# Sample positions spread over the key partitions by DMA instead of by TensorE, hits by one VectorE comparison per head, gathers in four PSUM banks

## The chip, the cores and the metric

One Trainium2 chip, the program on one of its cores. The metric is the device time of the whole program in microseconds (us). A profiled execution gives the span from the first to the last instruction and the records of each engine: TensorE (PE, with its weight loads as PEld), VectorE (DVE), ScalarE (ACT), GpSimd (POOL), SyncE (SP, which issues the DMAs).

## The reference

Two decoder layers on x of 32 sequences x 128 positions x 128 channels, with a context of 32 x 77 x 128. Every sublayer is added to its input and layer-normalized:

- layer 0: causal self-attention with ALiBi-like bias (16 heads of 8), cross-attention on the context (16 heads), a mixture of 8 experts with the best 2 mixed (Gelu);
- layer 1: linear attention (elu + 1), **sampled cross-attention**, a feed-forward block with spiking units.

The sampled cross-attention is where the change lies. For each position and head it reads keys and values of the context at 5 fractional places:

```
off  = (q @ Wq.T + bq) @ Woff.T + boff                  # 5 offsets a head
loc  = mod(ramp + off + position, length)
ix   = ((loc / 76 * 2 - 1 + 1) * 77 - 1) / 2            # a fractional row
x0   = floor(ix);  w1 = ix - x0;  w0 = 1 - w1
sk   = 0.5 * (w0 * K[x0] + w1 * K[x0 + 1])              # 0 outside 0..76
sv   = 0.5 * (w0 * V[x0] + w1 * V[x0 + 1])
out  = softmax(q . sk / sqrt(8)) @ sv                   # over the 5 samples
```

## The kernel before, in words

**Tiling.** Eight groups of B = 4 sequences; T = 4 x 128 = 512 columns. The work of a group is cut in two halves: "x" is layer 0, "y" is layer 1. `run` walks every engine through the same list `ORDER`: first x of group 0 alone, then seven passes in which x of group n and y of group n - 1 are interleaved step by step, then y of group 7 alone. Each engine executes its own instructions strictly in this order and meets the others at semaphores. A pass begins with the x steps "load", "xT0", "prep1", then a1 0 to 21 (self-attention, two chunks of software pipeline for every bank), "kv2", "xT1", "prep2", a2 0 to 21 (cross-attention), "xT2", "gates" and m 0 to 17 (the experts). `schedule` (L131) says after which x step which y step stands.

**The order around the change.** The y steps "place" 0 to 3 (`sample_places`) compute the floor, the weights w01 and the sample positions u with VectorE while a1 13 to 19 run; "uT" turns u by TensorE transposes into rows. Then come 17 steps ("head", 0) to ("head", 16). In step ("head", h) the hits of head h are made and the gather of head h - 1 runs. Every four heads there are "score" and "mix" (softmax over the samples and the weighted sum, VectorE with one exponential on ScalarE).

**Hits and gather before.** u and u squared go to two half-precision tiles uT of 80 rows x 512 (8 heads x 5 samples, twice). For each of the 80 (head, sample) pairs j TensorE multiplies the constant `pick` by uT (`spread`, L571): row k of the result is 2 k u - u * u, so that ScalarE's Relu with the bias 1 - k * k (L780) gives exactly 1 where u equals key k and 0 elsewhere. For heads 2 to 14 one of the five is done by VectorE instead (L1283). The hit tile of 96 keys x 512 is the stationary operand of the gather (L577): 2 batches x 3 bf16 parts of the table per (head, sample, half), 60 matmuls of 32 columns a head, into banks 6 and 7. `hit` is a ring of 10 tiles; the spreads take banks 4 and 5 in turn.

```
L660  work = [(p, n) for p in range(2) for n in range(NS)]
      for n in range(NS):
          if h < H:
              spread(g, h * NS + n)
          if 1 <= h <= H:
              gather(g, h - 1, *work[2 * n])
              gather(g, h - 1, *work[2 * n + 1])
```

After the gather, `weight` (L1189, VectorE, two a head) multiplies the gathered rows by w01 and frees the bank; POOL adds the two neighbours (L905).

**Beside it on the same engines**, in a step of a2: TensorE multiplies masked keys by q (S, 308 columns), transposes the probabilities of four steps back (L492) and multiplies them with the values of five steps back (`pt,VM`); VectorE takes row maxima and subtracts them (L987, L988) and divides (L995, L996); ScalarE takes the exponential (L701) and empties the transposes (L690); POOL masks the keys (L852).

**Queues.** All DMAs are issued by SP in the order of the list: weights at the start, xin and ctxin at each "load", the result at "out" (L440).

## Time and profile before

| | |
|---|---|
| device time, three runs | 2050.6, 2053.29 (median), 2055.49 us |
| profiled execution | 2053.6 us, its span 2051.8 us |
| instructions in the span | 40248 |
| PE, PEld | 1768.9 us (86%), 1315.6 us (64%) |
| DVE | 1387.1 us (68%) |
| ACT | 1007.3 us (49%) |
| POOL | 632.3 us (31%) |
| mean granted TensorE clock | 0.928 of full speed |
| DMA | 17.71 MB, mean 9 GB/s |

A pass takes 242.3 us (SP issues the xin loads at 1151.70 + 0.94 and 1393.95 + 0.94 us), x of group 0 alone runs until about 180 us, and y of group 7 alone from 1878.6 us to the end. The busy share is the time with at least one instruction of the engine under way. The granted clock is 1.00 at 2.4 GHz and 0.50 at 1.2 GHz.

### The profile page before, as it was taken

To read this page: it belongs to the slowest core of one execution; us is meant where nothing else is said; L and a number is where in the kernel's file an instruction comes from. 1 tells how busy PE (TensorE), PEld (TensorE's weight loads), DVE (VectorE), ACT (ScalarE), POOL (GpSimd) and SP (SyncE) were. 2 spreads that over 40 slices of the span, in tenths; PEclk is the share of its full clock that TensorE was granted. 3 is DMA by queue.
4 is the path that set the end of the run, shared out by engine and by line. 5 is a ranking of instruction groups with operands and counts; after the bars stand their busy time and mean duration, and the time that the engine had idled before them with its cause. 6 is when DMAs were issued, how large, how long until landed. Compare 5 with 4: busy or idle time off the path is not lost. (4 is left out here: it accounts for less than half of the span.)

```text
span 2051.8 us, 40248 instructions
## 1 busy us (share of the span) xinstructions
PE 1768.9 (86%) x16160; PEld 1315.6 (64%) x16160; DVE 1387.1 (68%) x3215; ACT 1007.3 (49%) x1911; POOL 632.3 (31%) x915
## 2 busy tenths in 40 slices
PE   7889799997989879898899979999798987998583
PEld 4656667665767657666676657766576766766352
DVE  4534867677766877668675786767776687765465
ACT  4433466345663466434664346634566246643261
POOL 7303442054310733126320344205431073210020
PEclk9999999999999999999899999999999999999555
DMA  6000000000000000000000000000000000000000
GB/s 206 1 1 1 1 2 2 1 14 1 2 2 11 4 2 2 1 14 1 2 2 1 14 1 2 2 1 14 1 2 2 14 1 2 2 1 6 1 2 6
DMA packets 14623, 17.71 MB, mean 9 GB/s; under 512 B 1000, under 2 KB 11656, under 8 KB 14056
## 3 DMA queue, kind: packets, MB, share of 16 engines
q1 hardware_dynamic: 14440, 15.14, 2.4%
q8 instruction: 131, 2.15, 0.4%
q14 instruction: 52, 0.43, 0.1%
HBM read 13.04 MB, written 2.10 MB: 7 GB/s over the span
## 5 line engine op out<-in xcount | busy, mean ns | idle before, releaser
L780 ACT ACTIVATE hit<-ps,keys 96x512 bf16<-96x512 f32 x536 | 343.6, 680 | 110.9 <-PE ps L448 101.3
L448 PEld LDWEIGHTS ps<-tab,hit 96*128 96x128 bf16 x7680 | 297.6, 101 | 91.6 <-issue 31.4
L448 PE MATMUL ps<-uT,pick 96*96 96x512 f16 x640 | 287.0, 451 | 33.8 <-ACT hit L780 25.3
L905 POOL TENSOR_TENSOR scratch<-scratch 128x160 f32<-128x160 f32 x256 | 142.9, 560 | 496.7 <-DVE scratch L1189 496.7
L448 PE MATMUL ps<-tab,hit 96*128 96x32 bf16 x7680 | 295.6, 180 | 0.0
L448 PE MATMUL ps<-pt,VM 96*128 96x128 f32 (+1 forms) x2048 | 281.9, 284 | 10.2 <-issue 10.2
L448 PEld LDWEIGHTS ps<-pt,VM 96*128 96x128 f32 (+1 forms) x2048 | 259.6, 199 | 16.5 <-issue 14.4
L752 ACT ACTIVATE hT<-ps 128x512 f32<-128x512 f32 x256 | 151.2, 597 | 233.2 <-PE ps L448 233.1
L448 PE MATMUL ps<-xT,w_fc 128*128 128x512 f32 x512 | 245.9, 619 | 21.3 <-ACT hT L752 21.3
L448 PE MATMUL ps<-KM,qT 128*128 128x308 f32 (+1 forms) x512 | 230.8, 541 | 36.9 <-POOL KM L852 11.5
L842 POOL TENSOR_TENSOR vare<-mv,power 128x4 f32<-128x4 f32 x48 | 9.6, 201 | 773.2 <-DVE mv L959 773.2
L448 PEld LDWEIGHTS ps<-w_proj,hT 128*128 128x128 f32 x2048 | 235.9, 192 | 16.3 <-issue 16.2
L1189 DVE TENSOR_TENSOR scratch<-ps,w 128x320 f32<-128x320 f32 x256 | 124.4, 488 | 171.8 <-PE ps L448 171.2
L448 PE MATMUL ps<-w_proj,hT 128*128 128x128 f32 x2048 | 237.8, 275 | 0.0
L852 POOL TENSOR_TENSOR KM<-kT,early 128x512 f32<-128x512 f32 (+1 forms) x256 | 222.7, 880 | 15.0 <-PE ps L448 9.6
L701 ACT ACTIVATE Pq<-Pq 128x512 f32<-128x512 f32 (+1 forms) x256 | 139.4, 545 | 175.2 <-POOL Pq L879 159.2
L492 PEld LDWEIGHTS ps<-early,Pq 128*77 128x77 f32 (+1 forms) x1024 | 126.1, 148 | 140.0 <-ACT Pq L701 72.1
L492 PE MATMUL ps<-early,Pq 128*77 128x128 f32 (+1 forms) x1024 | 162.8, 283 | 55.5 <-ACT pt L690 41.1
L690 ACT COPY pt<-ps 128x512 f32<-128x512 f32 (+1 forms) x256 | 148.3, 579 | 123.5 <-PE ps L492 120.6
L448 PEld LDWEIGHTS ps<-xT,w_fc 128*128 128x128 f32 x512 | 88.3, 197 | 140.1 <-ACT hT L752 97.6
L879 POOL TENSOR_TENSOR Pq<-Pq,mx 128x512 f32<-128x512 f32 x128 | 139.0, 1086 | 116.8 <-DVE mx L984 116.6
L448 PEld LDWEIGHTS ps<-KM,qT 128*128 128x128 f32 x512 | 82.0, 196 | 71.4 <-issue 33.2
(162 smaller groups left out, 2378.6 us busy)
## 6 DMA issues: line engine op xcount, KB each, us to landing
xin<-in_x_dram SPq DMA_DIRECT2D x8, 256.0 KB, 3.4
w_fc<-in_L_ffn_fc_w_dram SPq DMA_DIRECT2D x1, 2048.0 KB, 21.7
out_dram<-xs SPq DMA_DIRECT2D x16, 128.0 KB, 1.8
late<-in_late_dram SPq DMA_DIRECT2D x1, 1453.0 KB, 11.4
ctxin<-in_ctx_dram SPq DMA_DIRECT2D x8, 154.0 KB
hT<-in_mask_BxS_if_dram SPq DMA_DIRECT2D x1, 1232.0 KB, 13.3
bias<-in_c_bias_dram SPq DMA_DIRECT2D x1, 1024.0 KB, 8.4
pick<-in_c_pick_dram SPq DMA_DIRECT2D x1, 720.0 KB, 17.1
```

Of the source, the lines that this page charges most:

```text
L448: return pe.matmul(o, lhsT, rhs, start=start, stop=stop)
L492: m = pe.transpose(ap(("PT", s, k))[0:nk, n * P:(n + 1) * P], Pq[:, k % 4, n, 0:nk], ident[:, :])
L690: act.copy(dst, ap(name) if src is None else src).then_inc(em(name), 1)
L701: act.activation(Pq[:, k % 4, :, 0:nk], Pq[:, k % 4, :, 0:nk], ACT.Exp).then_inc(probs.sem, 1)
L752: act.activation(hT[:, e % 2, c, :], ap(name), ACT.Gelu).then_inc(em(name), 1)
L780: act.activation(hit[:, j % NHIT, :], ap(("hit", j))[0:NKP, :], ACT.Relu, bias=hitbias[:, :]).then_inc(em(("hit", j)), 1)
L842: pool.tensor_tensor(vare[:, :], mv[:, :, 1], power[:, 1, :], ALU.add).then_inc(done.sem, 1)
L852: pool.tensor_tensor(KM[:, i % 4, :, 0:nk], spread_rows(kT[:, b * nk:(b + 1) * nk], HC), headmask[:, c * HC:(c + 1) * HC].unsqueeze(2).bro ...
L879: pool.tensor_tensor(Pq[:, k % 4, :, :], Pq[:, k % 4, :, :], mx[:, k % 4, :].unsqueeze(2).broadcast_to([P, HC, P]), ALU.subtract)\
L905: pool.tensor_tensor(kvs[:, h % HH, 2 * p:2 * p + 2, :, :].rearrange("q b n e -> q (b n) e"), gwt[:, k % 4, :, :, 0, :].rearrange("q b n e ...
L1189: dve.tensor_tensor(gwt[:, k % 4, :, :, :, :].rearrange("q t n s e -> q t (n s) e"), src, bc(w, 2 * E), ALU.mult).then_inc(em(name), 1)
```

## The change

- The positions u (clipped to -2 .. 78, now in bf16, one tile uT of 80 rows x 512) are stored by one DMA to a device memory tensor u_rows. The square and the centring are gone (two linked VectorE operations and half the transposes less).
- For each head one DMA reads its five rows of u_rows and writes them to each of 80 partitions (NR = 80 in place of 96 keys), into one of four places of the ring `hit`.
- One VectorE comparison per head, in place, turns the 80 x 2560 bf16 positions into hits: equal to the number of the partition (`keyrow`) or not. Spreads, `pick`, ScalarE's Relu and VectorE's single rows are gone.
- The gather of a head is one unbroken run of 60 matmuls after one wait; its products alternate between banks 4, 5 and 6, 7.
- The head steps are placed anew: one after "kv2" in place of two, at most one between two x steps.

```diff
-VN = 3
-VECTOR_ROW = range(2, H - 1)
+NR = 80
+RING_H = 4
-CHAIN = (55, 77)
+CHAIN = (55, 75)
...
-    for j in range(HS):
-        banks.product(("hit", j), 4 + j % 2)
     for h in range(H):
         for p in range(2):
-            banks.product(("G", h, p), 6 + p)
+            banks.product(("G", h, p), 4 + 2 * (h % 2) + p)
...
-        ("a1", 18): [("place", 3)], ("a1", 20): ["uT"], "kv2": [("head", 0), ("head", 1)], ("a2", 1): [("head", 2)],
-        ("a2", 2): [("head", 3)], ("a2", 3): [("head", 4)],
-        ("a2", 4): [("head", 5), ("score", 0), ("head", 6), ("mix", 0)], ("a2", 5): [("head", 7)],
-        ("a2", 8): [("head", 8)], ("a2", 11): [("head", 9)], ("a2", 12): [("score", 1)], ("a2", 13): [("head", 10)],
-        ("a2", 14): [("mix", 1)], ("a2", 15): [("head", 11)], ("a2", 17): [("head", 12), ("head", 13)],
-        ("a2", 18): [("score", 2)], ("a2", 19): [("mix", 2)], ("a2", 20): [("head", 14)], ("a2", LAST): [("head", 15)],
+        ("a1", 18): [("place", 3)], ("a1", 20): ["uT"], "kv2": [("head", 0)], ("a2", 1): [("head", 1)],
+        ("a2", 2): [("head", 2)], ("a2", 3): [("head", 3)], ("a2", 5): [("head", 4)], ("a2", 6): [("score", 0)],
+        ("a2", 7): [("head", 5)], ("a2", 8): [("head", 6), ("mix", 0)], ("a2", 9): [("head", 7)],
+        ("a2", 11): [("head", 8)], ("a2", 12): [("head", 9), ("score", 1)], ("a2", 13): [("head", 10)],
+        ("a2", 14): [("mix", 1)], ("a2", 15): [("head", 11)], ("a2", 16): [("head", 12)],
+        ("a2", 18): [("head", 13), ("score", 2)], ("a2", 19): [("mix", 2)], ("a2", 20): [("head", 14)],
+        ("a2", LAST): [("head", 15)],
...
+        uT = sb("uT", [HS, T], BF16)
+        hit = sb("hit", [NR, RING_H, NS, T], BF16)
+        u_rows = nc.dram_tensor("u_rows", [HS, T], BF16).ap()
...
             def second(g, step):
-                if step == "out":
+                if step == "uT":
+                    sp.wait_ge(em("uT"), product_read(g, "uT"))
+                    for k in range(RING_H):
+                        sp.wait_ge(rows_loaded[k].sem, rows_loaded[k].at(g, 0))
+                    sp.dma_start(u_rows, uT[:, :]).then_inc(u_stored.sem, 16)
+                    sp.wait_ge(u_stored.sem, u_stored.at(g, 16))
+                elif step[0] == "head" and step[1] < H:
+                    h = step[1]
+                    if h >= RING_H:
+                        sp.wait_ge(wr(("G", h - RING_H, 1)), product_done(g, ("G", h - RING_H, 1)))
+                    rows = u_rows[h * NS:(h + 1) * NS, :].unsqueeze(0).broadcast_to([NR, NS, T])
+                    sp.dma_start(hit[:, h % RING_H, :, :], rows).then_inc(rows_loaded[h % RING_H].sem, 16)
+                elif step == "out":
...
             def gather(g, h, p, n):
-                j = h * NS + n
                 name = ("G", h, p)
-                pe.wait_ge(em(("hit", j)), product_read(g, ("hit", j)))
                 if n == 0:
+                    pe.wait_ge(hit_ready.sem, hit_ready.at(g, h + 1))
                     pe.wait_ge(em(name), bank_free(g, name))
...
-                        m = mm(ap(name)[:, o:o + 4 * E], hit[:, j % NHIT, b * P:(b + 1) * P],
-                               tab[:, b, part, h, :], start=(part == 0), stop=(part == 2))
+                        m = mm(ap(name)[:, o:o + 4 * E], hit[:, h % RING_H, n, b * P:(b + 1) * P],
+                               tab[0:NR, b, part, h, :], start=(part == 0), stop=(part == 2))
...
-                    for n in range(NS):
-                        if h < H:
-                            spread(g, h * NS + n)
-                        if 1 <= h <= H:
-                            gather(g, h - 1, *work[2 * n])
-                            gather(g, h - 1, *work[2 * n + 1])
+                    if h >= 1:
+                        for p in range(2):
+                            for n in range(NS):
+                                gather(g, h - 1, p, n)
...
                 elif step[0] == "head":
                     h = step[1]
-                    if 1 <= h <= H:
+                    if h < H:
+                        k = h % RING_H
+                        dve.wait_ge(rows_loaded[k].sem, rows_loaded[k].at(g, 16 * (h // RING_H + 1)))
+                        rows = hit[:, k, :, :]
+                        dve.tensor_scalar(rows, rows, keyrow[0:NR, 0:1], None, ALU.is_equal)\
+                           .then_inc(hit_ready.sem, 1)
+                    if h >= 1:
                         weight(g, h - 1, 0)
...
                         weight(g, h - 1, 1)
```

## Rows read from the trace of the kernel before

**Rows 1.** The page: busy time of the engines, share of the span.

```profile
span 2051.8 us, 40248 instructions
PE 1768.9 (86%) x16160; PEld 1315.6 (64%) x16160; DVE 1387.1 (68%) x3215; ACT 1007.3 (49%) x1911; POOL 632.3 (31%) x915
```

**Rows 2.** The page: groups of hits, spreads, weighting; busy us, mean ns, idle before.

```profile
L780 ACT ACTIVATE hit<-ps,keys 96x512 bf16<-96x512 f32 x536 | 343.6, 680 | 110.9 <-PE ps L448 101.3
...
L448 PE MATMUL ps<-uT,pick 96*96 96x512 f16 x640 | 287.0, 451 | 33.8 <-ACT hit L780 25.3
...
L1189 DVE TENSOR_TENSOR scratch<-ps,w 128x320 f32<-128x320 f32 x256 | 124.4, 488 | 171.8 <-PE ps L448 171.2
```

**Rows 3.** Windows: length, PE, PEld, DVE, ACT, POOL, clock, DMA; the last is L1283 alone.

```profile
1482.00:1557.00 75.00, 70.28 (x1035) 57.40 (x1034) 54.83 (x112) 51.93 (x104) 25.45 (x43) 0.98 0.01 2
...
1934.00:2007.00 73.00, 65.48 (x1040) 42.12 (x1040) 39.67 (x82) 46.12 (x71) 18.36 (x32) 0.50 0.01 2
...
1482.00:1557.00 75.00, 8.92 (x12) 0.98 0.01 2
```

**Rows 4.** Timeline of VectorE, sixth pass: start us, length us.

```profile
1473.77 1.12 DVE L966 TENSOR_SCALAR xs<-xb,mv,rs 128x128 f32<-128x128 f32 x4 [1.41 <-POOL rs L844]
...
1482.01 0.48 DVE L987 TENSOR_REDUCE mx<-ps 128x4 f32<-128x308 f32 x1 [3.27 <-PE ps L448]
...
1557.26 0.95 DVE L995 RECIPROCAL rden<-pv 128x128 f32<-128x128 f32 x1
```

**Rows 5.** Timeline of PE, sixth pass: one head step of a2.

```profile
1485.22 0.77 PE L448 MATMUL ps<-KM,qT 128*128 128x308 f32 x2
...
1488.17 0.42 PE L448 MATMUL ps<-uT,pick 96*96 96x512 f16 x1
1488.42 0.46 PE L448 MATMUL ps<-tab,hit 96*128 96x32 bf16 x12
1488.73 0.77 PE L448 MATMUL ps<-KM,qT 128*128 128x308 f32 x2
```

**Rows 6.** Timeline of PE and VectorE, y of group 7 alone.

```profile
1934.62 1.06 PE L448 MATMUL ps<-uT,pick 96*96 96x512 f16 x2 [0.87 <-ACT uT L690]
...
2003.66 2.17 PE L448 MATMUL ps<-tab,hit 96*128 96x32 bf16 x72
...
2007.00 0.83 DVE L1198 TENSOR_TENSOR scratch<-scratch,q 128x640 f32<-128x640 f32 x1 [0.64 <-POOL scratch L905]
...
2012.76 1.12 PE L662 MATMUL ps<-early,o 128*128 128x128 f32 x4 [6.93 <-DVE o L1214]
```

**Rows 7.** VectorE's instructions by line: duration ns min/median/max, first and last start.

```profile
L1129 DVE TENSOR_SCALAR scratch<-scratch x64: 319/327/328, 236.3 to 1930.9; 128x320 f32<-128x320 f32 x64
L1129 DVE TENSOR_SCALAR scratch<-scratch,late x8: 386/386/388, 235.3 to 1919.7; 128x320 f32<-128x320 f32 x8
...
L1227 DVE TENSOR_SCALAR scratch<-scratch x8: 426/427/428, 398.2 to 2035.0; 128x512 f32<-128x512 f32 x8
...
L996 DVE TENSOR_TENSOR oT<-pv,rden x64: 291/293/1506, 38.0 to 1800.6; 128x128 f32<-128x128 f32 x64
```

**Rows 8.** Timeline of VectorE and PE, fourth pass, at the same place as rows 4.

```profile
986.94 1.12 DVE L966 TENSOR_SCALAR xs<-xb,mv,rs 128x128 f32<-128x128 f32 x4 [1.41 <-POOL rs L844]
...
991.71 1.09 PE L453 MATMUL ps<-early,xs 128*128 128x128 f32 x4
...
997.67 0.48 DVE L987 TENSOR_REDUCE mx<-ps 128x4 f32<-128x308 f32 x1 [5.27 <-PE ps L448]
```

**Rows 9.** A window of the fourth pass; columns as in rows 3.

```profile
990.00:1000.00 10.00, 8.64 (x69) 4.72 (x66) 1.94 (x4) 3.92 (x8) 5.83 (x11) 0.50 0.01 2
```

**Rows 10.** The page: DMA issues, KB each, us from issue to landing.

```profile
xin<-in_x_dram SPq DMA_DIRECT2D x8, 256.0 KB, 3.4
...
out_dram<-xs SPq DMA_DIRECT2D x16, 128.0 KB, 1.8
...
rows<-in_rows_dram SPq DMA_DIRECT2D x1, 552.5 KB, 5.6
```

More of the change, by code:

```diff
@@ L268, in decoder @@
         bias1 = sb("bias1", [P, H, P])
-        pick = sb("pick", [NKP, HHS, NKP], F16)
         qscale1 = sb("qscale1", [P, 1])
@@ L384, in decoder @@
         uu_ready = signal("samples_ready", 1)
+        u_stored = signal("sample_rows_stored", 16)
+        rows_loaded = [signal(f"sample_rows_spread{k}", 16 * H // RING_H) for k in range(RING_H)]
+        hit_ready = signal("hits_ready", H)
         kvs_ready = signal("sampled_keys_values_ready", 2 * H)
@@ L410, in load_late @@
                 load(keys[:, :], a["keys"], w2_loaded, 1)
-                load(pick[:, :, :], a["c_pick"], w2_loaded, 1)
                 load(w3_fc[:, :, :], a["L0_ffn_fc_w"].rearrange("e d f -> d e f"), w2_loaded, 1)
@@ L569, in first @@
                     m.then_inc(wr(("expert", e)), 1)
-            def spread(g, j):
-                pe.wait_ge(em(("hit", j)), bank_free(g, ("hit", j)))
-                mm(ap(("hit", j))[0:NKP, :], pick[:, j % HHS, :], uT[:, j // HHS, :]).then_inc(wr(("hit", j)), 1)
             def gather(g, h, p, n):
-                j = h * NS + n
                 name = ("G", h, p)
-                pe.wait_ge(em(("hit", j)), product_read(g, ("hit", j)))
                 if n == 0:
+                    pe.wait_ge(hit_ready.sem, hit_ready.at(g, h + 1))
                     pe.wait_ge(em(name), bank_free(g, name))
@@ L638, in second @@
                     pe.wait_ge(uu_ready.sem, uu_ready.at(g, 1))
-                    for half in range(2):
-                        pe.wait_ge(em(("uT", half)), bank_free(g, ("uT", half)))
-                        for b in range(B):
-                            m = pe.transpose(ap(("uT", half))[0:2 * HHS, b * P:(b + 1) * P], uu[:, b, half, :],
-                                             ident[:, :])
-                        m.then_inc(wr(("uT", half)), 1)
+                    pe.wait_ge(em("uT"), bank_free(g, "uT"))
+                    for b in range(B):
+                        m = pe.transpose(ap("uT")[0:HS, b * P:(b + 1) * P], uu[:, b, :], ident[:, :])
+                    m.then_inc(wr("uT"), 1)
                 elif step[0] == "head":
@@ L771, in second @@
                 elif step == "uT":
-                    for half in range(2):
-                        take(g, ("uT", half), uT[0:2 * HHS, half, :], ap(("uT", half))[0:2 * HHS, :])
-                elif step[0] == "head":
-                    h = step[1]
-                    for n in range(NS):
-                        j = h * NS + n
-                        if h < H and not (n == VN and h in VECTOR_ROW):
-                            act.wait_ge(wr(("hit", j)), product_done(g, ("hit", j)))
-                            act.activation(hit[:, j % NHIT, :], ap(("hit", j))[0:NKP, :], ACT.Relu,
-                                           bias=hitbias[:, :]).then_inc(em(("hit", j)), 1)
+                    take(g, "uT", uT[:, :], ap("uT")[0:HS, :])
                 elif step[0] == "mix":
@@ L1172, in sample_places @@
                     ts(w01[:, :, :, 0], w01[:, :, :, 1], -1.0, ALU.mult, 1.0, ALU.add)
-                    ts(ia, idd, -2.0, ALU.max, float(NKEY + 1), ALU.min)
-                    halves = ia.rearrange("p b (s j) -> p b s j", s=2)
-                    ts(uu[:, :, :, 0:HHS], halves, float(NCTR), ALU.subtract)
-                    dve.tensor_tensor(uu[:, :, :, HHS:2 * HHS], uu[:, :, :, 0:HHS], uu[:, :, :, 0:HHS], ALU.mult)\
+                    dve.tensor_scalar(uu[:, :, :], idd, -2.0, float(NKEY + 1), ALU.max, ALU.min)\
                        .then_inc(uu_ready.sem, 1)
@@ L1315, in constants @@
     key = np.arange(NKP) - 1 - NCTR
-    pick = np.zeros((NKP, HHS, NKP), np.float16)
-    for j in range(HHS):
-        pick[j, j, :] = 2 * key
-        pick[HHS + j, j, :] = -1
     head = np.arange(D) // E
@@ L1326, in constants @@
         "token": q[:, None].copy(),
-        "pick": pick,
-        "hitbias": (1.0 - key.astype(np.float32) ** 2)[:, None].copy(),
+        "keyrow": (key.astype(np.float32) + NCTR)[:, None].copy(),
         "iskey": np.stack([(key >= -NCTR) & (key < NKEY - NCTR), np.arange(NKP) < NKEY], 1).astype(np.float32),
@@ L1364, in layout @@
     arrays["w5_offT"] = np.ascontiguousarray(given["L1_xattn_Woff"].T)
-    arrays["c_bias1"], arrays["c_pick"] = const["bias1"], const["pick"]
+    arrays["c_bias1"] = const["bias1"]
     return arrays
```

29 lines of the change are left out of this document (8 added, 21 removed).

## Prediction

> **What bounds the kernel now.** I read the busy shares first: TensorE is busy 86% of the span, VectorE 68%, ScalarE 49% [rows 1]. The groups of instructions say what the change touches: 640 spreads hold TensorE 287.0 us, and ScalarE's 536 hits take 343.6 us [rows 2]. A share is a mean over stages, so the windows come next. In the a2 stage of a pass (the reader should see that it lasts 75.25 us, from the first row maxima to the last division of attention [rows 4]) TensorE is busy 70.3 of 75 us and VectorE 54.8 [rows 3]; the heads sit almost wholly in that stage. VectorE's waits there are for TensorE: 171.2 us over the run in front of the weighting of gathered rows [rows 2]. So TensorE's order bounds a2. The timeline of one head step shows its make-up: from one S product to the next 3.51 us, of which a spread takes 0.25 and twelve gather matmuls 0.31 us, five times, so 2.9 us a head [rows 5]. The last y half stands alone and is bound by TensorE too, at a clock of 0.50: its 16 heads and four score/mix pairs run from 1934.62 to 2012.76, 78.1 us [rows 3, 6].
>
> **What the change does to TensorE.** A head loses five spreads, 5 x 0.25 = 1.25 us, and keeps 60 gather matmuls. Twelve take 0.31 us [rows 5], so 60 take 1.6; at the low clock 72 take 2.17 us [rows 6], so 60 take 1.8. The a2 window holds 12 whole heads and part of a thirteenth now (12.8 x 2.9 = 37 us). It will hold about 14 gathers, since none stands before a2 any more: 14 x 1.6 = 22.4. TensorE goes from 70.3 to 56 us.
>
> **VectorE gets 16 comparisons of 80 x 2560 bf16 a pass.** No row shows 16-bit data in and out, so I bound one. A one-input operation on SBUF takes 327 ns for 320 columns and 427 for 512, the last one a comparison: 0.52 ns a column, and a scalar read per partition adds 59 ns (386 for 327) [rows 7]. Out of PSUM it is twice that per column: 743 ns for 512 with such a scalar, against 488 for 320 without [rows 2, 3], 1.02 ns. By columns on SBUF, a comparison costs 386 + 2240 x 0.52 = 1.55 us. At PSUM's rate it costs 386 + 2560 x 1.02 - 320 x 0.52 = 2.8 us. By bytes, 2560 bf16 values are 1280 f32 columns: 386 + 960 x 0.52 = 0.89 us. I take 0.89, because the rows show a rate that follows where the data streams from, not the arithmetic, and both ends stay in play. The Trainium skill (VectorE: DVE Perf Modes, The perf-mode tier table) has tensor_scalar on bf16 in SBUF at four elements a cycle and f32 at two; no row here shows the former, and by it the price would be the one by bytes.
>
> In the window 12 of VectorE's own hit rows go (8.9 us [rows 3]), 13 comparisons come (11.5) and two weightings more (1.0): 54.8 becomes 58.4 us. Comparison and POOL can also meet: a two-input operation of 293 ns has taken up to 1506 [rows 7], and POOL is busy 34% of a2 [rows 3]. I add 0.34 x half of that 1.2 us, 0.2 each: 2.6, giving 61 us. TensorE alone as bound reached 94% (70.3 of 75); with 61 and 56 us on two engines that wait for each other twice per step I take 89%: 61 / 0.89 = 68.5 us. A pass gains 75.25 - 68.5 = 6.7 us in a2, seven passes 47 us. At 94% it would be 64.9 (gain 73 in all), at 81% nothing is left.
>
> **Between the halves (LN1).** Heads 0 and 1 now stand on TensorE ahead of the transposes of xs. From xs (1473.77) to the first maxima it takes 8.24 us [rows 4]. With nothing ahead, the transposes start 1.15 us after that row. But TensorE then idles in front of them, as in the fourth pass, where the clock read 0.50 and transposes to maxima took 997.67 - 991.71 = 5.96 us [rows 8, 9]. I take 1.15 + 5.96 = 7.1: 1.1 us gained in six passes, and 3.6 in the fourth, where 10.7 us passed from xs (986.94) to the maxima [rows 8]. Sum 10 us; at full clock it would be over 20.
>
> **DMA and what waits behind it.** SP now waits for uT, stores it (128 KB landed in 1.8 us, this is 80 KB), waits for that, and issues the rows, 400 KB each. Bounds: 256 KB landed in 3.4 us, a broadcast of 552.5 KB in 5.6 [rows 10]; I take 4.5, plus 0.5 us for each issue. uT to row 0 is 7.3 us. By the order of steps uT is made before xs, and VectorE has no other work between xs and the maxima, 7.1 us later by the estimate above, so most of the 7.3 and the first comparison are hidden. Later rows are issued when the gather four heads back ends, at least three steps ahead of use, over 7 us. Behind SP's waits stand only the result and the next load, both needed after the last head. POOL's queue has no new instruction. ScalarE loses 67 hits a pass, at nothing beyond what is counted, for TensorE's waits for it lie inside the 75.25. Two chained VectorE operations less, four transposes less and the `pick` load: nothing (beside a1 and the start), at most 1 us a pass.
>
> **The last y half.** Nothing hides there. Rows 0 land 7.3 us after uT; half the transposes, one copy of two and two VectorE operations less give 2 back, so some 5 us later than the spreads began (1934.62), 1939.7. A comparison (0.9) and half a gather (0.9) follow. Then a head costs the larger of VectorE's 0.9 + 2 x 0.49 [rows 2] = 1.9, TensorE's 1.8, and the ring of four, (0.5 + 4.5 + 0.9 + 1.8) / 4 = 1.9; say 2.0, and 16 of them 32 us. Four score/mix pairs at 5.8 (2007.00 to 2012.76 [rows 6]) less waits, 5.4: 21.6. It ends near 1995 to 1997 in place of 2012.76: 16 us gained.
>
> **Sum** against the profiled execution's 2053.6 us (span 2051.8 [rows 1] and 1.8 around; the median of the runs is 0.3 lower): 2053.6 - 47 - 10 - 16 = 1980. With the sharing of the two engines between 81% and 94% and LN1 at its bounds: 1945 to 2027.
>
> **Rivals.**
> - *TensorE's cut goes through whole.* VectorE's 20 idle us absorb the comparisons, a2 runs at 94%, LN1 at full clock: 2053.6 - 73 - 20 - 20 = about 1940. For it: VectorE's idle time is all waiting for TensorE [rows 2]. Against: 61 against 56 us.
> - *The comparison goes by columns, 1.55 us.* 13 x 0.66 = 8.6 us more, (61 + 8.6) / 0.92 = 75.7: a2 gains nothing, the last half 5, LN1 10: about 2038. Each further 0.1 us costs 11.
> - *The other side: the comparison goes at PSUM's rate, 2.8 us.* VectorE is the bound of every head step: 26 us more a pass, so from 2038 another 1.25 x 110, about 2175. It decides from some 1.7 us a comparison. Against: the SBUF rows [rows 7].
> - *The clock.* The last y half held 0.50 although TensorE was busy 65 of 73 us with spreads and gathers [rows 3]; a2 reads 0.98 with f32 products between them. If a2 fell to 0.50, its 34 us of attention would double: 68 + 14 x 1.8 = 93 us of TensorE, up to 2200; one or two steps cost 2 us a pass. Shorter gathers thin out what is not f32, which speaks against it; a colder start speaks for it.
> - *POOL and the comparison lock each other out.* A 1506 ns record for a 293 ns operation with POOL at work [rows 7] shows the wait. If each comparison pays 0.6 instead of 0.2, a pass loses 5.7 us: about 2020. The skill (SBUF — State Buffer, Who interferes with whom) says that a two-port VectorE mode and a GpSimd instruction take an exclusive lock, for the whole instruction; that would put it on both engines, and the trace agrees as far as two-input operations go.
> - *The rows land late* (8 us): the ring becomes 2.8 us a head; only the last half pays, 13 us: 1993.
>
> **Chances.** Forecast 0.52, whole cut 0.10, by columns 0.09, lock 0.07, late rows 0.05 (all faster), nothing gained 0.03, PSUM's rate 0.07, clock 0.07. So faster 0.83, same 0.03, slower 0.14, where within 0.2% (4 us) counts as the same; that is about what a measurement of this kernel can tell. The range 1930 to 2042 leaves out both slow cases and parts of others, some 0.2.
>
> **What would show it.** The comparison's mean near 0.89 us; VectorE's busy time in a2 near TensorE's; a2 near 68 us; no ScalarE wait in front of TensorE; clock 0.50 around the first S products; a pass at 234 us in place of 242; waits of VectorE for the row DMAs only in the last half. I am wrong if the comparison reads 1.5 us or more, if a2's clock falls, or if VectorE waits for rows inside the passes.

## The result and the profile after

The changed kernel takes 1964.96 us (median of 4 runs, 1952.85 to 1969.83) against 2054.19 us: ratio 0.9556, 95% interval 0.9532 to 0.9579. It is faster by 4.4%. Its profiled execution took 1952.85 us, 12 below the median, so its stages are read against the profiled execution of before (2053.6 us); a likely reason why its own runs differ by 17 us is given at `e9_warm2`.

First the page of the changed kernel: the engines, the comparison and the weighting as groups (busy us, mean ns, idle before), and the row transfers (KB, us to landing).

```profile
span 1951.0 us, 38505 instructions
...
PE 1589.1 (81%) x15488; PEld 1231.8 (63%) x15488; DVE 1406.8 (72%) x3223; ACT 668.6 (34%) x1367; POOL 641.3 (33%) x914
...
L1175 DVE TENSOR_TENSOR scratch<-ps,w 128x320 f32<-128x320 f32 x256 | 117.1, 482 | 44.9 <-PE ps L459 44.6
...
L1268 DVE TENSOR_SCALAR hit<-hit,keys 80x2560 bf16<-80x2560 bf16 x128 | 121.5, 949 | 9.0 <-DMA hit<-u_rows 8.9
...
hit<-u_rows SPq DMA_DIRECT2D x128, 400.0 KB, 3.5
```

TensorE lost 180 us of busy time and ScalarE 339; VectorE gained only 20 [rows 1]. VectorE's wait in front of the weighting fell from 171.8 to 44.9 us [rows 2]: TensorE no longer holds it. All of VectorE's waiting for row transfers is 8.9 us, and the last timeline below shows that it lies in the last half.

The windows of the second attention, fifth and second overlapped pass, and of the last y half (length, PE, PEld, DVE, ACT, POOL, granted clock):

```profile
1193.00:1255.00 62.00, 55.66 (x1068) 50.76 (x1066) 56.25 (x115) 21.76 (x54) 24.59 (x42) 0.95 0.25 82
500.00:566.00 66.00, 58.85 (x1069) 53.51 (x1068) 56.49 (x115) 21.66 (x54) 24.59 (x42) 0.90 0.25 77
...
1858.00:1908.00 50.00, 27.82 (x960) 26.92 (x960) 44.17 (x87) 0.81 (x3) 22.61 (x32) 0.50 0.43 123
```

These answer to [rows 3]. TensorE had 70 of 75 us; now both engines have 55 to 57 of 62, and VectorE is ahead by a hair. The second window has the same instructions and the same VectorE time, but a clock of 0.90, and its stage takes 3.3 us longer. In the last half TensorE is no longer the busy one: 27.8 of 50 us, VectorE 44.2.

VectorE's timeline in the fifth pass, the stretch of [rows 4]:

```profile
1185.63 1.93 DVE L955 TENSOR_SCALAR xs<-xb,mv,rs 128x128 f32<-128x128 f32 x4 [1.42 <-POOL rs L833]
1187.48 0.95 DVE L1268 TENSOR_SCALAR hit<-hit,keys 80x2560 bf16<-80x2560 bf16 x1
1192.79 0.48 DVE L976 TENSOR_REDUCE mx<-ps 128x4 f32<-128x308 f32 x1 [4.36 <-PE ps L459]
...
1255.29 0.95 DVE L984 RECIPROCAL rden<-pv 128x128 f32<-128x128 f32 x1
```

From xs to the first maxima 7.16 us, from there to the last division 62.50. Read like this, with the means over the seven passes that have both halves (us), and the last y half as the time from the last gate copy to the sum behind y5:

```
stage                        before   after
xs to first maxima (LN1)       8.59    7.67
second attention (a2)         75.14   64.13   (62.5 in three passes, 64.0 in one, 65.8 in three)
last division to gate (LN2)   11.68   11.77
last gate copy to y5's sum   205.43  183.30
```

The span lost 100.8 us: 8.0 up to the gate copy of the first overlapped pass, 70.7 in the six after it (353.76 to 1811.29 before, 345.78 to 1732.65 after: 231.1 us a pass in place of 242.9), 22.1 behind the last.

TensorE in the fifth pass, the stretch that answers to [rows 5]:

```profile
1197.80 0.77 PE L459 MATMUL ps<-KM,qT 128*128 128x308 f32 x2
1198.41 1.66 PE L459 MATMUL ps<-tab,hit 80*128 80x32 bf16 x60
1199.91 0.77 PE L459 MATMUL ps<-KM,qT 128*128 128x308 f32 x2
```

From S to S it is 2.11 us in place of 3.51: the 60 gathers stand in one run, 1.5 us from their start to the next S.

Last, the start of the last half, all engines (start, length):

```profile
1852.90 0.58 ACT L688 CAST uT<-ps 80x512 bf16<-80x512 f32 x1 [15.52 <-PE ps L646]
1853.51 0.33 SPq L440 DMA_DIRECT2D u_rows<-uT  x1
1855.16 6.58 SPq L447 DMA_DIRECT2D hit<-u_rows  x5
1858.67 0.88 DVE L1268 TENSOR_SCALAR hit<-hit,keys 80x2560 bf16<-80x2560 bf16 x1 [6.94 <-DMA hit<-u_rows]
1859.65 1.76 PE L459 MATMUL ps<-tab,hit 80*128 80x32 bf16 x60 [6.79 <-issue]
1861.53 0.88 DVE L1268 TENSOR_SCALAR hit<-hit,keys 80x2560 bf16<-80x2560 bf16 x1 [1.98 <-DMA hit<-u_rows]
```

The two waits for rows, 6.94 and 1.98 us, are the whole 8.9 of the page. From the store's issue to the first comparison it is 5.2 us: 1.65 for the store and its wait, 3.5 for the first rows. From the end of the last position operation (1851.73) to the transposes of the sampled output (1911.99) the last half takes 60.3 us; in the kernel before it took 81.0 (from 1931.77 to the 2012.76 of [rows 6]).

### The profile page after: what moved, and what is told of

The parts are those of the page before. It is cut to its first block and busy times, and to the rows that moved or that the text cites. A ratio compares the mean times of both kernels' runs of the same rounds, so it can differ in the third digit from the quotient of the medians.

```text
span 1951.0 us, 38505 instructions
## 1 busy us (share of the span) xinstructions
PE 1589.1 (81%) x15488; PEld 1231.8 (63%) x15488; DVE 1406.8 (72%) x3223; ACT 668.6 (34%) x1367; POOL 641.3 (33%) x914
## 5 line engine op out<-in xcount | busy, mean ns | idle before, releaser
L459 PE MATMUL ps<-KM,qT 128*128 128x308 f32 (+1 forms) x512 | 244.0, 569 | 64.3 <-DVE Pq L977 37.2
L459 PE MATMUL ps<-pt,VM 96*128 96x128 f32 (+1 forms) x2048 | 290.5, 290 | 4.1 <-issue 4.1
L459 PEld LDWEIGHTS ps<-pt,VM 96*128 96x128 f32 (+1 forms) x2048 | 268.2, 205 | 7.6 <-issue 5.5
L459 PEld LDWEIGHTS ps<-tab,hit 80*128 80x128 bf16 x7680 | 215.0, 98 | 39.8 <-DVE hit L1268 22.5
L459 PE MATMUL ps<-tab,hit 80*128 80x32 bf16 x7680 | 216.6, 180 | 27.6 <-DVE hit L1268 20.3
L841 POOL TENSOR_TENSOR KM<-kT,early 128x512 f32<-128x512 f32 (+1 forms) x256 | 227.3, 897 | 16.8 <-PE ps L459 10.6
L503 PEld LDWEIGHTS ps<-early,Pq 128*77 128x77 f32 (+1 forms) x1024 | 128.6, 150 | 138.7 <-ACT Pq L699 70.7
L459 PEld LDWEIGHTS ps<-KM,qT 128*128 128x128 f32 x512 | 86.7, 206 | 107.2 <-issue 65.3
L1175 DVE TENSOR_TENSOR scratch<-ps,w 128x320 f32<-128x320 f32 x256 | 117.1, 482 | 44.9 <-PE ps L459 44.6
L1078 DVE SCALAR_TENSOR_TENSOR xb<-ps,gw,xb 128x128 f32<-128x128 f32 x224 | 63.0, 344 | 95.0 <-PE ps L459 94.8
L1268 DVE TENSOR_SCALAR hit<-hit,keys 80x2560 bf16<-80x2560 bf16 x128 | 121.5, 949 | 9.0 <-DMA hit<-u_rows 8.9
```

Source lines behind the costliest of these rows:

```text
L459: return pe.matmul(o, lhsT, rhs, start=start, stop=stop)
L503: m = pe.transpose(ap(("PT", s, k))[0:nk, n * P:(n + 1) * P], Pq[:, k % 4, n, 0:nk], ident[:, :])
L841: pool.tensor_tensor(KM[:, i % 4, :, 0:nk], spread_rows(kT[:, b * nk:(b + 1) * nk], HC), headmask[:, c * HC:(c + 1) * HC].unsqueeze(2).bro ...
L1078: m = dve.scalar_tensor_tensor(out=ys[:, b, :], in0=ap(name)[:, b * P:(b + 1) * P], scalar=gw[:, b, e:e + 1], in1=(ys if e else xs)[:, b, ...
L1175: dve.tensor_tensor(gwt[:, k % 4, :, :, :, :].rearrange("q t n s e -> q t (n s) e"), src, bc(w, 2 * E), ALU.mult).then_inc(em(name), 1)
L1268: dve.tensor_scalar(rows, rows, keyrow[0:NR, 0:1], None, ALU.is_equal)\
```

## The experiments

Medians in us, the ratio to the kernel before with its 95% interval, and stage means as in the table above.

```
kernel          us       ratio, interval           LN1   a2     LN2    last
after           1964.96  0.9556 (0.9532-0.9579)    7.67  64.13  11.77  183.3
e1_twice        2045.57  0.9962 (0.9949-0.9975)    7.66  73.16  13.39  197.7
e2_short        1929.36  0.9397 (0.9382-0.9413)    7.59  60.86  11.29  179.8
e3_two_banks    1971.65  0.9598 (0.9582-0.9615)    7.76  65.13  12.13  184.5
e4_spreads      2048.02  0.9977 (0.9957-0.9996)    6.96  74.83  12.15  205.2
e6_old_order    1981.99  0.9653 (0.9638-0.9667)    9.58  65.12  11.47  182.5
e7_warm         1942.78  0.9463 (0.9448-0.9477)    6.27  62.99  11.72  182.3
e8_act          1998.38  0.9722 (0.9704-0.9740)    7.74  69.65  11.82  184.1
e9_warm2        1933.11  0.9417 (0.9403-0.9431)    5.96  61.97  11.82  183.2
e10_warm_all    1927.75  0.9377 (0.9362-0.9393)    6.01  62.90  10.85  187.6
e11_head16      1932.29  0.9406 (0.9392-0.9420)    6.34  61.97  11.08  183.6
e12_act_warm    1980.04  0.9630 (0.9609-0.9650)    6.16  68.53  11.82  184.3
e13_act_spaced  1983.89  0.9658 (0.9642-0.9674)    7.73  67.88  11.83  183.9
```

### Is VectorE the bound now? Twice the work, and a fifth of the comparison

```diff
+                        link(g, dve.tensor_scalar(rows, rows, 0.0, None, ALU.add))
                         dve.tensor_scalar(rows, rows, keyrow[0:NR, 0:1], None, ALU.is_equal)\
```

> VectorE goes over each head's rows twice: ahead of the comparison it adds 0.0 to them, the same shape and type (0.88 us each, 16 in a pass, 128 in all), with one wait on itself behind it. Theory A, VectorE now sets the pace of the second attention (busy 56.3 of 62 to 66 us): the 13 of them that lie in it cost 0.9 each, 11 to 12 us in each of the seven passes that overlap, and 14 in the last half: 80 + 14, so some 2050 to 2065, and the second attention goes from 64 to about 75 us. Rival B, TensorE sets it (55 to 59 us busy at the granted clock), and VectorE's 6 to 9 idle us take up most of it: 3 to 5 us a pass, 14 in the last half, 1990 to 2015. Rival C, neither does, the order of waits does, with slack on both: under 2 us a pass, 1965 to 1985.

It came to 2045.57, 81 us above the changed kernel; a2 rose by 9.0 us to 73.2 and the last half by 14.4. The second pass over the rows took 0.92 us in the mean. VectorE by line in that kernel (ns, min/median/max):

```profile
L1268 DVE TENSOR_SCALAR hit<-hit x128: 810/816/1223, 263.8 to 1996.5; 80x2560 bf16<-80x2560 bf16 x128
L1269 DVE TENSOR_SCALAR hit<-hit,keys x128: 881/882/3194, 264.8 to 1997.5; 80x2560 bf16<-80x2560 bf16 x128
```

13 x 0.92 = 11.9 us of work made 9.0 us of time in a2: three quarters. VectorE's busy time in the stage rose by 10.9 us, as neighbours overlap. Part of the 9.0 goes with TensorE's clock, which reads 0.78 to 0.91 over the single stages here and 0.90 to 0.95 in the changed kernel. Theory A said all of the work and its range begins 4 us too high; B and C are out.

```diff
-                        rows = hit[:, k, :, :]
+                        rows = hit[:, k, 0:1, :]
```

> The comparison covers one of the five samples of a head, 512 columns in place of 2560; the other four are left out, so their rows go into the gathers as they came. About 0.2 to 0.25 us in place of 0.88, so VectorE has 8 us less in each second attention and 10 less in the last half. Theory A (VectorE first, TensorE close behind with 55 to 59 us busy): the attention falls by 3 to 5 us until TensorE holds it, the last half by 8 to 10: 1920 to 1935. Rival B (TensorE already sets it): under 1 us a pass, 8 to 10 in the last half, 1948 to 1958. Rival A' (VectorE alone, TensorE far from it): the whole 8 us a pass, 1895 to 1905.

1929.36, inside A's range, but by another sum. The comparison of 512 columns took 344 ns in place of 878:

```profile
L1268 DVE TENSOR_SCALAR hit<-hit,keys x128: 339/344/2836, 260.7 to 1877.7; 80x512 bf16<-80x512 bf16 x128
```

and the window of its fifth second attention reads

```profile
1182.00:1243.00 61.00, 55.38 (x1068) 50.59 (x1067) 50.12 (x116) 21.74 (x54) 24.63 (x42) 0.95 0.27 83
```

VectorE has 6 us less, TensorE the same 55.4, and the stage takes 60.86 in every pass, 3.3 us less than the changed kernel's mean: 1.6 us against its passes of 62.5 at the same clock of 0.95, and 1.6 because its longer passes no longer occur. The last half gained 3.5 and not 8 to 10: there the gathers of one head take TensorE 1.76 us at its low clock, about what the head took before (1.69). So more VectorE work costs three quarters of itself, and 6 us less bring half of themselves, or a quarter at an equal clock. The change has brought the two engines level. That a further gain needs both is the reading of these two runs; none lightened both.

### The banks, and the spreads put back as dead work

```diff
-            banks.product(("G", h, p), 4 + 2 * (h % 2) + p)
+            banks.product(("G", h, p), 6 + p)
```

> The gathers of a head use banks 6 and 7 alone, as in the kernel before; all else is as in the changed kernel. If the banks are a minor part: 0 to 1 us a pass, and in the last half, where TensorE must now wait for the weights of the head ahead, 3 to 8 us: 1968 to 1980. If the four banks are a main source of the gain: 4 us a pass or more and 10 in the last half, over 2000. If they bring nothing: 1963 to 1967.

1971.65, 0.4% above the changed kernel (ratios 0.9598 and 0.9556; the intervals, 0.9582 to 0.9615 and 0.9532 to 0.9579, only just do not meet). The banks are the minor part. Of the 1.0 us that a2 lost in the mean, 0.3 to 0.4 stand between passes of the same kind (62.8 to 62.5, 66.2 to 65.8); for the rest, four passes and not three are of the long kind and only one is of the short. The last half lost 1.2 us only: VectorE is the busy engine there (44.2 of 50 us), and TensorE's wait for a bank seems to hide beside it.

```diff
...
+                    work = [(p, n) for p in range(2) for n in range(NS)]
+                    for n in range(NS):
+                        if h < H:
+                            mm(ps[0:96, 4 + (h * NS + n) % 2, :], tab[:, 0, 0, 0:3, :], tab[:, 1, 0, :, :])
+                        if h >= 1:
+                            gather(g, h - 1, *work[2 * n])
+                            gather(g, h - 1, *work[2 * n + 1])
```

> Two banks for the gathers as in e3_two_banks, and TensorE does the spreads' work again without a use: five dead matmuls a head, 96 by 512 in bf16, into banks 4 and 5, each ahead of two gathers as before. They cost 0.25 us each at the full clock, 65 of them in a second attention 16 us. Theory A, the gain came from the spreads that left TensorE: TensorE has 71 to 75 us again, the attention takes 74 to 76, so 10 to 12 us a pass, and the last half gets 15 to 22 back: 85 to 105 us above e3_two_banks, near 2055 to 2075. Rival B, the gain came from ScalarE and the waits between engines at the hits: then dead spreads, which wait for nothing, fit in part: under 50 us above e3_two_banks, below 2025.

2048.02, 76 us above `e3_two_banks`: below A's 85 to 105, far from B's 50. A window of its second attention:

```profile
1236.00:1311.00 75.00, 71.19 (x1139) 58.02 (x1138) 57.32 (x116) 21.66 (x54) 24.79 (x42) 0.98 0.22 68
```

The reader should set it beside the first row of [rows 3]: TensorE is busy 71.2 of 75 us here and 70.3 there, VectorE 57.3 and 54.8, ScalarE 21.7 and 51.9, and the stage lasts 74.83 us here and 75.14 there. With the spreads on TensorE the stage lasts the same whether ScalarE or VectorE makes the hits: TensorE's 640 spreads, not the hits, were what the kernel before paid for. (The run keeps the comparisons on VectorE, the new places and the relieved ScalarE together; whether these cancel each other it can't tell.) Against `e3_two_banks` a2 rose by 9.7 us a pass, just under A's 10 to 12, the last half by 20.7, and LN1 fell by 0.8: in two passes its clock read 0.93 and it took 5.96 us. That gives back 6 us of the 9 that are missing to A's 85.

### The places of the heads

```diff
-"kv2": [("head", 0)], ("a2", 1): [("head", 1)], ("a2", 2): [("head", 2)], ("a2", 3): [("head", 3)], ...
+"kv2": [("head", 0), ("head", 1)], ("a2", 1): [("head", 2)], ("a2", 2): [("head", 3)], ("a2", 3): [("head", 4)],
+("a2", 4): [("head", 5), ("score", 0), ("head", 6), ("mix", 0)], ("a2", 5): [("head", 7)], ...
```

> The changed kernel with the places of heads, scores and mixes of the kernel before: two heads ahead of the second layer norm, heads 5 and 6 with score 0 and mix 0 in one chunk step. If the places are minor, as VectorE's total work is the same (56 of 62 to 66 us busy): 0 to 3 us a pass, 1965 to 1988. If they carry a main part of the gain: 5 us a pass or more, 2000 and up. If the old ones are as good or better: 1955 to 1965.

1981.99, within the first case. 17 us, of which LN1 makes the larger part: 9.58 against 7.67 us, 13 in seven passes, and a2 another 7 (65.12 against 64.13). Of the moved steps only head step 1 stands in LN1; it puts gathers and a second comparison ahead of the first scores.

### Does the clock cost what it seems to?

The changed kernel's second attentions are of different length: three take 65.8 us, three 62.5 and one 64.0. VectorE's timeline at the same place in a pass of 65.9 us and in one of 62.5:

```profile
301.31 0.98 DVE L1268 TENSOR_SCALAR hit<-hit,keys 80x2560 bf16<-80x2560 bf16 x1
305.41 0.49 DVE L1175 TENSOR_TENSOR scratch<-ps,w 128x320 f32<-128x320 f32 x1 [3.12 <-PE ps L459]
...
767.13 0.98 DVE L1268 TENSOR_SCALAR hit<-hit,keys 80x2560 bf16<-80x2560 bf16 x1
769.47 0.49 DVE L1175 TENSOR_TENSOR scratch<-ps,w 128x320 f32<-128x320 f32 x1 [1.35 <-PE ps L459]
```

and the granted clock in windows of two us around the first of them:

```profile
298.00:300.00 2.00, 1.89 (x12) 1.59 (x10) 1.99 (x5) 0.58 (x1) 0.72 (x2) 0.62 0.01 5
300.00:302.00 2.00, 1.36 (x3) 0.95 (x4) 1.95 (x4) 0.61 (x2) 1.61 (x3) 0.50 0.00 0
302.00:304.00 2.00, 2.00 (x12) 2.00 (x11) 0.29 (x1) 0.95 (x2) 0.00 (x0) 0.50 0.00 0
304.00:306.00 2.00, 2.00 (x64) 1.94 (x63) 0.49 (x1) 0.00 (x0) 0.02 (x1) 0.67 0.00 0
306.00:308.00 2.00, 2.00 (x23) 1.80 (x20) 1.81 (x5) 0.58 (x1) 1.69 (x3) 1.00 0.49 175
```

VectorE works on mix 0 there, TensorE idles 1.74 us ahead of 296.97, and its clock then goes to 1.2 GHz for some 7 us. The pass of 62.5 us has the same idle stretch (1.76 us ahead of 762.79) and a fall behind it too, but of half that length:

```profile
762.00:764.00 2.00, 1.21 (x3) 0.80 (x4) 1.93 (x5) 0.46 (x1) 0.00 (x0) 0.68 0.73 205
764.00:766.00 2.00, 2.00 (x11) 2.00 (x10) 1.97 (x5) 0.58 (x1) 0.90 (x2) 0.50 0.00 0
766.00:768.00 2.00, 2.00 (x16) 1.61 (x15) 1.97 (x4) 0.83 (x3) 1.44 (x3) 0.97 0.00 0
```

By the granted clock of all seven, the three passes of 65.8 us have two falls, a short one some 10 us into the stage and a long one at mix 0; the three of 62.5 have only a short one at mix 0, and the one of 64.0 only the short one at 10 us. To show that this is the cause, TensorE was given dead products of 128x128 by 128x512 in f32 where it idles, three behind kv2:

```diff
+            def fill(g, n, name=("G", 0, 0)):
+                pe.wait_ge(em(name), bank_free(g, name))
+                for _ in range(n):
+                    mm(ap(name), ident[:, :], w6_fc[:, :])
...
                         pe.wait_ge(tab_ready.sem, tab_ready.at(g, B))
+                        fill(g, 3)
```

> TensorE multiplies three dead 128x128 by 128x512 products in f32 into a free bank behind kv2, while it would wait for the layer norm of the first attention; that is where its granted clock falls to 0.50 in some passes, and stays there over the first scores. Theory, the clock costs what the passes show that differ by it alone: the stretch from xs to the first maxima goes from 7.7 to about 6 us (5.95 in the passes of the kernel with dead spreads whose clock was 0.94 to 0.96 there), the second attention from 64.1 to 62.5: 14 to 23 us in seven passes, 1942 to 1951. Rival, the fill only moves the fall to another place, or the waits there are VectorE's and ScalarE's: 1960 to 1968. Rival, the dead products run at the low clock (1.7 us each) and hold up the transposes of xs: 1970 to 1985.

1942.78, as the theory had it: LN1 6.27 us. The fall at 10 us is gone from all passes. The second attention has two kinds, four of 63.8 us at 0.95 with the long fall at mix 0 and three of 62.0 at 1.00 without it: that fall costs 1.8 us. Two more products behind mix 0:

```diff
+                elif step == ("mix", 0):
+                    fill(g, 2, ("G", 6, 0))
```

> As e7_warm, and two dead products more behind mix 0, into the bank that head 6 takes next, where TensorE idles 1.8 us in each pass and its clock falls to 0.50 in those passes whose second attention takes 65.8 and not 62.5 us. Theory: all seven passes take 62.5 or less, and the layer norm's stretch 6: 1938 to 1948, 0 to 5 below e7_warm. Rival: the clock there is steady with the first fill alone, and the two products cost 0.5 to 1.5 us a pass: 3 to 10 above e7_warm.

1933.11 us, 1.5% below the changed kernel (0.9417, its interval 0.9403 to 0.9431, against 0.9532 to 0.9579). Its expectation said 0 to 5 below `e7_warm`; it is 10 below. Two windows of it, between the halves and over the second attention:

```profile
1177.00:1183.00 6.00, 4.64 (x25) 2.14 (x24) 2.82 (x7) 1.18 (x2) 4.80 (x9) 1.00 0.60 154
1182.00:1244.00 62.00, 55.85 (x1074) 50.13 (x1072) 56.28 (x115) 21.64 (x54) 24.52 (x42) 1.00 0.26 82
```

The clock reads 1.00 in both, and all seven passes are alike: LN1 5.95 to 5.97, a2 61.96 to 61.98. The runs too: 1932.63 to 1935.45, where those of the changed kernel lie between 1952.85 and 1969.83. That the spread of its runs comes from how often the clock falls is what this suggests, and the mean clock of its runs agrees (0.898 in the one of 1952.85 us, 0.891 to 0.892 in the other three); it is not shown, as only one run of each has a trace.

The other two places of a pass with a low clock, filled in the same way (three products behind the gathers of head steps 14 and 15, two at place 2, three a chunk later):

```diff
-        ("a1", 18): [("place", 3)], ...
+        ("a1", 17): [("fill", 3)], ("a1", 18): [("place", 3)], ...
...
+                    if h in (14, 15):
+                        fill(g, 3, ("G", h, 0))
+                elif step == ("place", 2) or step[0] == "fill":
+                    fill(g, step[1], "uT")
```

> e9_warm2 and dead products in the two other stretches of a pass in which its trace shows the clock at 0.50: three behind the gathers of head steps 14 and 15 (TensorE idles 2.8 and 3.1 us behind them, the clock is 0.50 to 0.70 from the last chunk to the gates), two in the step of place 2 and three one chunk later (it idles 1.7 and 3.6 us there, 0.50 for some 9 us behind that). Theory, what lies on TensorE in these stretches runs at twice the rate: transposes of xs 1.12 to 0.6, gate products 2.05 to 1.1, first hidden products 2.8 to 1.75, the last attention products of the first attention likewise: 2.5 to 5 us a pass, 1896 to 1916. Rival, VectorE and the waits between engines set the pace there (5.2 to 5.8 of 6 us busy at the end of the first attention): 0 to 1.5 us a pass, 1922 to 1934. Rival, the dead products come in the way of transposes that were ready: above 1936.

1927.75, but its runs lie between 1923.3 and 1933.4, and its profiled one took as long as `e9_warm2`. LN2 fell by 1.0 us, then four second attentions took 63.6 in place of 62.0 because the clock fell some 10 us after their start, as in

```profile
953.00:959.00 6.00, 4.25 (x71) 3.15 (x71) 5.90 (x13) 1.51 (x3) 3.83 (x7) 0.92 0.52 154
959.00:965.00 6.00, 6.00 (x87) 5.54 (x86) 2.89 (x6) 1.47 (x4) 1.70 (x4) 0.79 0.04 14
```

and the last half, which runs the dead products too, took 4 us more. So what LN2 gained was mostly given back, in part because the fall moved to another place. By the ratios it is worth 0.4% (0.9377 against 0.9417).

```diff
-        "xT2": [("head", 16)], ...
+        "gates": [("head", 16)], ...
```

> e9_warm2 with head step 16 (60 gathers, two weights) behind the gates, not ahead of them. The gathers took 1.7 to 1.8 us between the transposes of xs and the gate products, so the gate comes that much earlier, and VectorE, idle for 1.4 us ahead of it, weighs the head later. If the gate is on the path: the stretch from the last reciprocal to the gate 11.8 to some 10.2, 1 to 1.7 us a pass, 1921 to 1927. If what follows (score 3 and the table behind the weights) takes it back: 1930 to 1936.

1932.29 against 1933.11: the same. The gate came 0.74 us earlier (LN2 11.08), but a pass still takes 228.7 us: what follows took it back, half of it LN1, 6.33 in place of 5.96. `e7_warm`, `e9_warm2`, `e10_warm_all` and `e11_head16` all lie below the changed kernel with intervals that do not meet its own; this step was not put together with `e10_warm_all`.

### Was ScalarE's relief worth anything?

The prediction gave it nothing. Dead activations put its load back, four at each head, each with a wait on itself:

```diff
+                elif step[0] == "head" and step[1] < H:
+                    act.wait_ge(em("uT"), product_read(g, "uT"))
+                    for _ in range(4):
+                        act.activation(qT2[0:HS, :], uT[:, :], ACT.Relu).then_inc(dead.sem, 1)
+                        deads[0] += 1
+                        act.wait_ge(dead.sem, dead.at(g, deads[0]))
```

> ScalarE gets four dead activations a head, 80 by 512 into f32, one behind the other with a wait on itself: about 0.6 us each and 0.1 to 0.2 for the wait, 35 to 40 us of a second attention, so that its busy time is that of the kernel before (52) or a little more. If its relief from the hits is worth little: 0 to 3 us a pass, 1965 to 1988; a part of it because four in a row delay the copy of a chunk's transposes by up to 3 us. If the relief was a main source of the gain: 7 us a pass or more, over 2013.

1998.38, 33 us above the changed kernel: between its two cases. ScalarE is busy 51.6 to 53.1 us of a second attention, as in the kernel before [rows 3]. Its clock there is 0.83 to 0.93, so the same was tried with the products of `e9_warm2`:

```diff
                         pe.wait_ge(tab_ready.sem, tab_ready.at(g, B))
+                        fill(g, 3)
...
+                elif step == ("mix", 0):
+                    fill(g, 2, ("G", 6, 0))
```

> The dead activations of e8_act (four a head) in e9_warm2, whose clock is 1.00 through the second attention. They cost 33 us without the dead products, where the clock was 0.83 to 0.93. If the clock was a main part of that cost: 10 to 20 us above e9_warm2, 1943 to 1953. If it is the chunks' copies and exponentials that come late behind four activations in a row: 28 us or more, 1961 to 1975. The clock itself need not stay at 1.00.

1980.04, 47 above `e9_warm2` and above both cases. The clock fell again (0.87 to 0.93 over the second attention) in spite of the dead products, so this run does not part the clock from the waits. Last, the same load spread over the chunk steps:

```diff
+        if x[0] == "a2":
+            order += [("y", ("dead", 3 if x[1] % 3 == 1 else 2))]
...
-                elif step[0] == "head" and step[1] < H:
+                elif step[0] == "dead":
                     act.wait_ge(em("uT"), product_read(g, "uT"))
-                    for _ in range(4):
+                    for _ in range(step[1]):
```

> The dead activations of e8_act on the changed kernel, two or three behind each of the 22 chunk steps of the second attention (51 a pass, some 52 lay in it before) in place of four at each head. If the 33 us that e8_act cost come from four in a row ahead of a chunk's exponential or copy: under 12 us above the changed kernel, 1965 to 1977. If ScalarE's relief itself is worth them, as each chunk's chain runs through ScalarE three times: 25 to 50 us above, 1990 to 2015. The last half is read apart, since there all of them stand close together.

1983.89, 19 above: between the two cases. (The two profiled executions lie 30 us apart, as that of the changed kernel is 12 below its median.) Waits of the changed kernel, TensorE's transposes of the probabilities first (busy, mean ns, idle before and its releasers):

```profile
L503 PE MATMUL ps<-early,Pq 128*77 128x128 f32 (+1 forms) x1024 | 165.2, 286 | 53.9 <-ACT pt L688 39.3 <-ACT yo L688 14.6
...
L1175 DVE TENSOR_TENSOR scratch<-ps,w 128x320 f32<-128x320 f32 x256 | 117.1, 482 | 44.9 <-PE ps L459 44.6
```

and of `e13_act_spaced`:

```profile
L507 PE MATMUL ps<-early,Pq 128*77 128x128 f32 (+1 forms) x1024 | 166.5, 288 | 66.4 <-ACT pt L692 51.5 <-ACT yo L692 14.7
...
L1186 DVE TENSOR_TENSOR scratch<-ps,w 128x320 f32<-128x320 f32 x256 | 118.0, 483 | 70.1 <-PE ps L463 69.8
```

TensorE waits 12 us more for ScalarE's copies (pt), and VectorE 25 us more for the weighting behind TensorE's gathers. A part of that is the clock again. In three passes of `e13_act_spaced` it falls at the same two places and for as long as in the changed kernel's passes of 65.8 us; the window of one answers to the second row above (500 to 566):

```profile
504.00:571.00 67.00, 58.47 (x1068) 53.01 (x1066) 56.43 (x115) 48.19 (x99) 24.56 (x42) 0.90 0.24 76
```

Such a stage takes 67.4 us against 65.8, at 0.90 both: 1.6 us, or some 11 in seven passes if all were alike. The mean rose by 3.8 (64.13 to 67.89), so more than half of what a2 lost goes with the clock's falls, of which there are more here. So of the 33 us of `e8_act` some 19 are the load spread out, its falls included, and 14 the four in a row. `e4_spreads`, with TensorE at 71 of 75 us, has a relieved ScalarE and takes as long as the kernel before; that ScalarE's load costs something only now that TensorE is light fits this, but no run adds the load with TensorE heavy.

## Why the prediction was right, and where not

The forecast, 1980, lies 15 us above the median and 27 above the profiled execution (1952.85), on which the stages are read.

- **TensorE bounds a2, and its cut is the gain: right.** TensorE's 56 us in a2 came as forecast (55.7 of 62). Putting the spreads back gave a2 74.83 us (before 75.14) and 76 of the 83 us that lie between `e3_two_banks` and the kernel before. (A small slip on the way: five times 0.25 and 0.31 us are 2.8 and not 2.9 us a head.)
- **Comparison 0.89 us by bytes: right.** 878 ns at the median. By columns (1.55) and at PSUM's rate (2.8) are out. From 344 ns for 512 columns to 878 for 2560 it is 0.26 ns a column, half of the 0.52 of f32 [rows 7]. The Trainium skill (VectorE: DVE Perf Modes, The perf-mode tier table) has tensor_scalar on bf16 in SBUF at twice f32's rate; the trace agrees.
- **VectorE's a2 load, 61 us: mis-sized, it is 56.7 (mean of the seven stages; 55.0 before).** The forecast added 6.2 us and 1.7 came. Of the difference, 1.6 is the comparison beside POOL, put at 0.89 + 0.2 us where its mean in a2 is 0.96. Another 1.2 is an instruction that the forecast left as it was: the product of 1506 ns in [rows 7] stood once in each stage, and in the changed kernel all of its kind in these stages take 0.29 us; the longest of the whole run is 980 ns. And 1.3 is overlap: durations add up to more than busy time, by 3.7 us a stage before and 5.0 after. VectorE's product by the reciprocal, duration ns min/median/max:

```profile
L985 DVE TENSOR_TENSOR oT<-pv,rden x64: 291/292/980, 37.3 to 1722.2; 128x128 f32<-128x128 f32 x64
```

- **The engines' share of 89%: the value came, not the rule.** 56.7 / 64.1 is 88%, but the share is no property of the stage: it is 92% in `e1_twice` (67.6 of 73.2) and 82% in `e2_short` (50.0 of 60.9). So a2 takes 64.1 and not 68.5, and seven passes give 77 us, not 47. This is the main miss of size.
- **Lock rival: out as a price for every comparison, but a thing that happens at fixed places.** Over all 128 comparisons the mean is 949 ns and the median 878; 14 of them, two in each pass, take 1214 to 1226. Each of these starts while POOL is in a product of keys (L841) and ends 0.68 us behind it:

```profile
1199.31 0.70 POOL L841 TENSOR_TENSOR KM<-kT,early 128x308 f32<-128x308 f32 x1
1199.47 1.22 DVE L1268 TENSOR_SCALAR hit<-hit,keys 80x2560 bf16<-80x2560 bf16 x1
```

The Trainium skill (SBUF — State Buffer, Who interferes with whom) has the two engines lock each other out for a whole instruction, and the trace agrees for these. POOL's additions behind the weights take 578 ns on the mean and 560 before.

- **LN1 7.1 us, 10 us in all: 7.67, 6.4 us.** The clock is as forecast, 0.50 to 0.74 there, and in the four passes at 0.50 throughout the transposes to maxima take the forecast 5.95 us (5.1 to 5.4 in the others). The term that failed is the 1.15 us from xs to the transposes: it is 2.03 in all seven passes. The first two of the four xs operations take 0.72 and 0.74 us where they took 0.35, and POOL's products of keys now run beside them, the same meeting as in the lock rival (the same four take 1.11 us in the last half at 1919.38, where no product of keys runs):

```profile
1185.56 1.36 POOL L841 TENSOR_TENSOR KM<-kT,early 128x308 f32<-128x308 f32 x2
1185.63 1.93 DVE L955 TENSOR_SCALAR xs<-xb,mv,rs 128x128 f32<-128x128 f32 x4 [1.42 <-POOL rs L833]
```

`e6_old_order` shows that head 1 ahead of the first scores costs 1.9 us a pass. In `e9_warm2`, with the clock at 1.00, LN1 is 5.96: 2.03 and 3.93.

- **Last half 16 us: 20.7 over the stretch of the forecast.** The head costs 1.69 us (VectorE's 0.97 and 0.87 with overlaps), not 2.0: 5 us in 16 heads. Store to first comparison took 5.2 us where it was put at 7.3: the store and its wait 1.65 in place of 2.3, the first rows 3.5 in place of 5.0 with their issue. Rows late only there: right.
- **ScalarE's relief at nothing beyond what is counted: wrong.** With TensorE light the same load costs 19 to 33 us, by its placing, a part of it along with TensorE's clock. The prediction reasoned from a stage that TensorE held, and priced with it a stage that TensorE no longer holds.
- **The clock rival: small but real.** No a2 fell to 0.50 as a whole. Every one has a fall or two, which cost 0.5 us in the best passes (62.5 against the 62.0 of `e9_warm2`) and 3.9 in the worst (65.8), and LN1 pays in every pass: with both taken away (`e9_warm2`) the kernel is 1.5% faster, some 30 us.
- **Whole cut, 1940: nearer than the forecast in two of three terms.** Its 64.9 us for a2 (64.1 came) and its 20 us in the last half (20.7) are what was measured; its 20 us of LN1 at full clock did not come by itself (6.4) and needed the dead products. Its reason, that VectorE's idle time absorbs the comparisons, does not hold: in `e1_twice` more of the same work costs three quarters of itself.

In sum a2 and the last half were priced too high and LN1 0.6 us a pass too low, and 1980 became 1965. The change, the engine and the direction were reasoned rightly; that the number is within 1% owes something to luck, for the gain in a2 came out at 77 us in place of 47, and the median happens to lie 12 us above the run whose stages are read.

## What to carry to other kernels

When one engine is cut until another is level with it, both directions must be priced: here more VectorE work costs three quarters of itself and less brings half, or a quarter at an equal clock. A saving on a third engine that was put at nothing while the first one bound must be priced again in the new stage. And when the busiest engine gets lighter, look where it idles just ahead of dense work: five dead products a pass, put where it idled anyway, gave 1.5%.

## What the runs showed that was not expected

- A short idle of TensorE costs more than itself: 1.74 to 1.76 us of it at mix 0 are followed by a clock of 1.2 GHz, for some 7 us in one pass and for half of that in another of the same run, and the wait of VectorE for the next gathers is 3.12 us in the one and 1.35 in the other.
- VectorE's operations of one input in SBUF (xs, the comparison) lengthen where they meet POOL's products of keys: xs from 0.35 to 0.72 us, the comparison from 0.88 to 1.22. Where the two meet depends on the order of all engines, so a change elsewhere can move it.
- Filling all idle stretches did not hold the clock at 1.00 everywhere: in `e10_warm_all` it fell some 10 us into four second attentions, in which it had been 1.00 in all seven with fewer products. Why is open.
- In the last half the clock stays at 0.50, with TensorE busy 27.8 of 50 us there, and so it did in the kernel before, with TensorE busy 65.5 of 73 [rows 3].
